# Local attention layers: scores and output products for two ticks at a time, and engine orders for even and odd slots

**Trace summary.** The page is one execution under the profiler, slowest core; times in us unless marked ns, Lnnn a source line. Parts: engine busy times, 40 slices in busy tenths (PEclk is TensorE's granted clock), DMA queues, the critical chain, the costliest instruction groups (busy, mean ns, idle before and its releaser), DMA issues.

```text
span 2530.1 us, 98074 instructions
## 1 busy us (share of the span) xinstructions
PE 2408.6 (95%) x36438; PEld 1706.8 (67%) x36442; DVE 1996.6 (79%) x4388; ACT 1882.4 (74%) x6630; POOL 1764.9 (70%) x1605
## 2 busy tenths in 40 slices
PE   7999888879999999999999999999999999899999
PEld 6888555546666666666666666666667666477874
DVE  5555699978888888888888888888888888655644
ACT  4777799868888888888888888888888888533323
POOL 2888887488888888888888888888888888222200
PEclk9999999989999999999999999999999999899999
DMA  4111210021112111211112111211111111100000
GB/s 123 15 15 16 51 14 13 10 85 36 33 34 66 38 36 33 59 42 42 33 41 59 42 33 34 64 38 39 33 54 47 41 33 34 33 1 1 1 1 17
DMA packets 177876, 91.06 MB, mean 36 GB/s; under 512 B 40974, under 2 KB 174328, under 8 KB 177408
## 3 DMA queue, kind: packets, MB, share of 16 engines
q1 hardware_dynamic: 168574, 80.42, 11.8%
q0 software_dynamic: 8192, 4.21, 1.5%
q10 hardware_dynamic: 642, 0.15, 0.0%
HBM read 30.57 MB, written 3.76 MB: 14 GB/s over the span
## 4 chain that ended last, share of the span: by engine, by line
PE 82%; DVE 9%; issue 5%; POOL 2%; ACT 1%; SPq 0%; DMA 0%; DVEq 0%; POOLq 0%; ACTq 0%
PE bank L1197 13%; PE bank L1214 9%; PE scores L1249 7%; PE bank L1260 7%; PE bank L1204 6%; PE scores L1231 6%; PE bank L1186 3%; PE bank L1292 3%; PE bank L1310 2%; PE bank L639 2%; PE bank L1301 2%; PE scores L1225 2%; DVE rg_prod L1011 2%; PE scores L671 2%; PE bank L1934 1%
## 5 line engine op out<-in xcount | busy, mean ns | idle before, releaser
L1636 POOL TENSOR_TENSOR rs<-ssc,neg_half 128x8 f32<-128x8 f32 x384 | 643.5, 1676 | 39.0 <-DVE ssc L1456 39.0
L1626 POOL TENSOR_TENSOR t_pair<-qn_pair,tabs 128x512 f32<-128x512 f32 x384 | 488.8, 1273 | 12.2 <-DVE qn_pair L1444 11.6
L1564 ACT ACTIVATE pr<-scores,negmax 128x64 f32<-128x64 f32 x1536 | 460.3, 311 | 48.8 <-DVE negmax L1464 23.8
L1616 POOL TENSOR_TENSOR pr<-pr,rec 128x256 f32<-128x256 f32 x384 | 235.1, 612 | 283.1 <-DVE rec L1436 283.1
L1197 PE MATMUL bank<-wqk,xs 128*128 128x512 f32 x768 | 403.8, 608 | 11.2 <-DVE qn_pair L1444 10.1
L1564 ACT ACTIVATION_READ_ACCUMULATOR pr<-scores,negmax 128x1 f32 x1536 | 311.3, 203 | 0.0
L1083 POOL DMA_INDIRECT rg_win<-rg_images,share_down x256 | 256.2, 1001 | 71.2 <-issue 54.9
L1452 DVE TENSOR_REDUCE ss<-sq 128x8 f32<-128x512 f32 x384 | 261.1, 680 | 33.3 <-ACT sq L1587 32.4
L1444 DVE TENSOR_TENSOR qn_pair<-bank,rs 128x512 f32<-128x512 f32 x384 | 257.4, 670 | 27.2 <-POOL rs L1636 27.0
L1555 ACT COPY vt<-bank 128x256 f32<-128x256 f32 x361 | 135.1, 374 | 188.4 <-issue 188.1
L1417 DVE TENSOR_TENSOR qr_pair<-t_pair 128x512 f32<-128x512 f32 x384 | 266.2, 693 | 0.3 <-issue 0.2
(11 more groups left out here) (313 smaller groups left out, 5498.8 us busy)
## 6 DMA issues: line engine op xcount, KB each, us to landing
rg_prod<-vt SPq DMA_DIRECT2D x1536, 32.0 KB, 1.9
wqk<-in_L_ffn_Wqkv SPq DMA_DIRECT2D x20, 256.0 KB, 2.9
rg_win<-rg_images,share_down POOLq DMA_INDIRECT x256
wv<-in_L_ffn_Wqkv SPq DMA_DIRECT2D x20, 128.0 KB, 2.3
wo<-in_L_ffn_Wo SPq DMA_DIRECT2D x20, 128.0 KB
w<-in_L_ffn_W SPq DMA_DIRECT2D x6, 341.0 KB
rg_images<-rg_prod SPq DMA_DIRECT2D x1, 1625.0 KB, 8.4
ZT<-in_x SPq DMA_DIRECT2D x4, 256.0 KB, 4.1
```

The costliest lines, as they stand in the source:

```text
L1564: ex = act.activation(pr[t % 2][:, h * BAND:(h + 1) * BAND], sl_ps[:, h // 2, h % 2 * BAND:(h % 2 + 1) * BAND], ACT.Exp, bias=negmax[t % 2 ...
L1626: pool.tensor_tensor(t2[t % 2][:, :].rearrange("p (i h f e) -> p i h f e", i=2, h=GH, f=2), qn[t % 2][:, :].rearrange("p (i h f e) -> p i ...
L1636: pool.tensor_tensor(rs[t % 2][:, :], ssc[t % 2][:, :], neg_half[:, 0:8], ALU.pow)\
```

**Timings so far.**

- time, median of 3 runs: 2529.63 us (2529.62 to 2531.93)
- the profiled execution: 2531.94 us, span 2530.1 us
- busy share of the span: PE 95%, PE weight loads 67%, VectorE 79%, ScalarE 74%, GpSimd 70%
- granted TensorE clock: 0.99 over the span, 1.00 from 640 to 2180 us
- from 640 to 2180 us, the local layers: PE busy 1509.3 of 1540 us, VectorE 1325.8, ScalarE 1273.4, GpSimd 1247.6
- ticks made from 900 to 1900 us: 231
- chain of work that ended last: PE 82%, VectorE 9%, issue 5%, GpSimd 2%, ScalarE 1%

**Reference program.**

```python
def attn_layer(x, Wqkv, qs, ksc, Wo):
    q, k, v = split_heads(x @ Wqkv)
    q, k = l2norm(q) * qs, l2norm(k) * ksc
    q, k = rotary(q), rotary(k)
    # each window of 32 queries sees its own and the previous window's keys, 64 in all
    sim = jnp.einsum('bhwie,bhwje->bhwij', bq, bk2) * 8.0
    attn = jax.nn.softmax(jnp.where(mask, -jnp.finfo(sim.dtype).max, sim), -1)
    return merge_heads(jnp.einsum('bhwij,bhwje->bhwie', attn, bv2)) @ Wo
...
for i in range(6):
    x = attn_layer(shift_tokens(x), ...) + x
    x = ffn_layer(shift_tokens(x), ...) + x      # layer norm, 128 -> 2 x 341, gelu gate, 341 -> 128
```

**Modification.** Two neighbouring ticks, an even and the next odd one, are scored together in an odd slot and their output products are made together in an odd slot four slots later; values and the feed-forward step stand between the two. The pair's outputs are copied by one ScalarE instruction and projected together in the next even slot. One VectorE instruction takes the row maxima of both ticks. The order of VectorE, ScalarE and GpSimd differs in even and odd slots, the exponentials of the even tick are split around the copy of the values, and the rotary terms, values, probabilities and projections come one to three slots later after a tick's start. More buffers lie between the stages: three for xs and qkT, four for the probabilities and the far values, six for the values. PSUM scores now hold two ticks, and TensorE waits once, ahead of the scores, until the last pair's exponentials and output copy are done. Left out below: functions that only became named pieces of the slot, and the loads of weights moved by a slot or two.

```diff
-L_QKV, L_ROPE, L_COS, L_SUM, L_TURN, L_SCORE, L_V, L_MOVE, L_EXP, L_PROB, L_PROJ = 1, 2, 3, 4, 5, 6, 5, 6, 7, 8, 9
+L_QKV, L_ROPE, L_COS, L_SUM, L_TURN, L_V, L_EXP, L_REC, L_PROB, L_PROJ = 1, 2, 3, 4, 5, 6, 8, 9, 10, 11
+L_SCORE, L_ATTEND, L_OUT = 7, 11, 12
...
-        sl_ps, ol_ps = scores[:, :, 0:P], scores[:, :, P:2 * P]
+        sl_ps = scores[:, :, 0:2 * P].rearrange("p r (i k) -> p r i k", i=2)
+        ol_ps = scores[:, :, 2 * P:4 * P].rearrange("p c (i n) -> p c i n", i=2)
...
+        qkT_local = qkT + [e_spare[:, 13 * F:14 * F]]
+        vt_local = [v[:, :] for v in vt] + [e_spare[:, 14 * F + i * GV:14 * F + (i + 1) * GV] for i in range(2)]
+        pr_local = [pr[i % 2][:, i // 2 * GB:(i // 2 + 1) * GB] for i in range(4)]
...
-                    near, far = vt[t % 3], vx[t % 2]
+                    near, far = vt_local[t % 6], vx[t % 4]
                     sp.wait_ge(a.v_moved, TICKS + t + 1)
-                    sp.wait_ge(a.o_ready, TICKS + t - 1)
+                    if t >= 4:
+                        sp.wait_ge(a.o_ready, TICKS + t - 3)
...
-        def projections(u, place):
-
-            for t in range(max(u - L_PROJ - 2, 0), u - L_PROJ + 1):
-                step = (t + L_PROJ - FFN_FIRST) % FFN_EVERY if t + L_PROJ >= FFN_FIRST else 2
-                to, where = LATER.get(step, (step, 2))
-                if live(t) and (t + L_PROJ + to - step, where) == (u, place):
-                    yield t
+        def pair_at(u, lag):
+
+            return (u - lag, u - lag + 1) if (u - lag) % 2 == 0 and live(u - lag) else None
+
+        def through(t):
+
+            return TICKS + min(max(t, 0), LOCAL)
...
-            def score(t, u):
-                pe.wait_ge(a.qkT_moved, TICKS + t + 1)
-                pe.wait_ge(a.exp_ready, TICKS + t)
-                if live(u - 1 - L_PROB):
-                    pe.wait_ge(a.oT_moved, TICKS + u - L_PROB)
-                st = qkT[t % 2]
+            def score(pair_, u):
+                pe.wait_ge(a.qkT_moved, TICKS + pair_[1] + 1)
                 for r in range(2):
-                    pe.matmul(sl_ps[:, r, :].rearrange("p (a k) -> p a k", a=2), ident16[:, :],
-                              over(local_mask[:, :], [P, 2, BAND], 1), start=True, stop=False, skip_group_check=True)
-                for pair in range(2):
-                    for key, lo in BLOCKS:
+                    pe.matmul(sl_ps[:, r, :, :].rearrange("p i (a k) -> p (i a) k", a=2), ident16[:, :],
+                              over(local_mask[:, :], [P, 4, BAND], 1), start=True, stop=False, skip_group_check=True)
+                for t in pair_:
+                    st = qkT_local[t % 3]
+                    for pair in range(2):
+                        for key, lo in BLOCKS:
+                            for r in range(2):
+                                row = slice(r * HD, (r + 1) * HD)
+                                mm = pe.matmul(sl_ps[lo:lo + WINDOW, r, t % 2, pair * BAND:(pair + 1) * BAND],
+                                               st[row, pair * P + lo:pair * P + lo + WINDOW],
+                                               st[row, (2 + pair) * P + key:(2 + pair) * P + key + BAND],
+                                               start=False, stop=True, skip_group_check=True)
+                mm.then_inc(a.sc_ready, 2)
+
+            def attend(pair_):
+                pe.wait_ge(a.pT_moved, TICKS + pair_[1] + 1)
+                for t in pair_:
+                    pe.wait_ge(a.v_spread[t % 2], 64 * (t // 2 + 1))
+                    for k, (_, lo, hi) in enumerate(SPANS):
                         for r in range(2):
-                            row = slice(r * HD, (r + 1) * HD)
-                            mm = pe.matmul(sl_ps[lo:lo + WINDOW, r, pair * BAND:(pair + 1) * BAND],
-                                           st[row, pair * P + lo:pair * P + lo + WINDOW],
-                                           st[row, (2 + pair) * P + key:(2 + pair) * P + key + BAND],
-                                           start=False, stop=True, skip_group_check=True)
-                mm.then_inc(a.sc_ready, 1)
-
-            def attend(t, u):
-                pe.wait_ge(a.pT_moved, TICKS + t + 1)
-                pe.wait_ge(a.v_spread[t % 2], 64 * (t // 2 + 1))
-                pe.wait_ge(a.oT_moved, TICKS + t)
-                if live(u - L_EXP):
-                    pe.wait_ge(a.exp_ready, TICKS + u - L_EXP + 1)
-                for k, (_, lo, hi) in enumerate(SPANS):
-                    for r in range(2):
-                        for pair in range(2):
-                            row = slice(pair * HD, (pair + 1) * HD)
-                            at = SLOT_V[k][pair] * P + r * HD
-                            values = vt[t % 3] if k == 2 * pair else vx[t % 2]
-                            mm = pe.matmul(ol_ps[r * HD:(r + 1) * HD, pair, lo:hi], values[row, at:at + HD],
-                                           pT[t % 2][row, r * P + lo:r * P + hi],
-                                           start=True, stop=True, skip_group_check=True)
-                mm.then_inc(a.o_ready, 1)
+                            for pair in range(2):
+                                row = slice(pair * HD, (pair + 1) * HD)
+                                at = SLOT_V[k][pair] * P + r * HD
+                                values = vt_local[t % 6] if k == 2 * pair else vx[t % 4]
+                                mm = pe.matmul(ol_ps[r * HD:(r + 1) * HD, pair, t % 2, lo:hi], values[row, at:at + HD],
+                                               pT[t % 2][row, r * P + lo:r * P + hi],
+                                               start=True, stop=True, skip_group_check=True)
+                mm.then_inc(a.o_ready, 2)
+
+            def clear(u):
+                if pair_at(u, L_SCORE) or pair_at(u, L_ATTEND):
+                    pe.wait_ge(a.exp_ready, through(u - L_SCORE))
+                    pe.wait_ge(a.oT_moved, through(u - L_ATTEND))
...
-            def slot(u):
-                if live(u - L_QKV):
-                    queries(u - L_QKV)
-                if live(u - L_PROB):
-                    turn_probs(u - L_PROB, u)
-                for t in projections(u, 0):
-                    project(t)
-                if live(u - L_TURN):
-                    turn_queries(u - L_TURN)
-                for t in projections(u, 1):
-                    project(t)
+            def feed_forward(u):
                 c, step = ffn_step(u)
                 if c is not None:
                     ffn(c, step)
                 c = ffn_last(u)
                 if c is not None:
                     down(c, 2)
+
+            def slot(u):
+                if live(u - L_PROB):
+                    turn_probs(u - L_PROB, u)
+                if live(u - L_QKV):
+                    queries(u - L_QKV)
+                if live(u - L_TURN):
+                    turn_queries(u - L_TURN)
+                clear(u)
+                if pair_at(u, L_SCORE):
+                    score(pair_at(u, L_SCORE), u)
                 if live(u - L_V):
                     values(u - L_V)
-                if live(u - L_SCORE):
-                    score(u - L_SCORE, u)
-                if live(u - L_PROB):
-                    attend(u - L_PROB, u)
-                for t in projections(u, 2):
+                feed_forward(u)
+                if pair_at(u, L_ATTEND):
+                    attend(pair_at(u, L_ATTEND))
+                for t in pair_at(u, L_OUT) or ():
                     project(t)
...
-            def maximum(t, u):
-                if live(t):
-                    dve.wait_ge(a.sc_ready, TICKS + t + 1)
-                    if live(u - L_PROB):
-                        dve.wait_ge(a.o_ready, TICKS + u - L_PROB + 1)
-                    dve.wait_ge(a.exp_ready, TICKS + t - 1)
-                    dve.tensor_reduce(negmax[t % 2][:, :].rearrange("p (r a) -> p r a", r=2),
-                                      sl_ps.rearrange("p r (a k) -> p r a k", a=2), AX.X, ALU.max, negate=True)\
-                        .then_inc(a.negmax_ready, 1)
+            def maximum(u):
+                scored = pair_at(u, L_SCORE)
+                if scored:
+                    dve.wait_ge(a.sc_ready, TICKS + scored[1] + 1)
+                    dve.wait_ge(a.oT_moved, through(u - L_ATTEND + 2))
+                    dve.wait_ge(a.exp_ready, TICKS + scored[0])
+                    dve.tensor_reduce(negmax_pair[:, :].rearrange("p (r i a) -> p r (i a)", r=2, i=2),
+                                      sl_ps.rearrange("p r i (a k) -> p r (i a) k", a=2), AX.X, ALU.max, negate=True)\
+                        .then_inc(a.negmax_ready, 2)
...
+            def even_slot(u):
+                cosines(u - L_COS)
+                if bursts(u - 1):
+                    pT_copy(u - L_PROB)
+                inverse(u - L_REC)
+                turned(u - L_SUM)
+                feed_forward(u)
+                maximum(u - 1)
+                summed(u - L_QKV)
```

(170 more changed lines are left out.)

38 lines of the change are left out of this document (13 added, 25 removed).

**Forecast.** The prediction took TensorE to bound the local layers. Pairing's 38 us plus 11 us of hidden wait, less 8 us for pipeline fill and drain and 5 us at the gate, gave 36 us less: 2494 us, range 2445 to 2548 us.

**After the run.** New time over old: 1.0046, so close to no change.

The changed kernel takes 2542.86 us (2539.51 to 2547.76), the kernel before 2530.35 us in the same comparison: a ratio of 1.0046, 95% interval 1.0036 to 1.0057. It is slower by half a per cent, where 2494 us had been forecast.

The account below looks back on a forecast made before the run.

Parts of the forecast that it names:

- its term for TensorE's waits: Local layers: 11 us saved on the wait ahead of the scores, 5 us allowed for new waits at the single gate.
- TensorE bounds the local layers: From 640 to 2180 us TensorE is busy 1509 of 1540 us, at 4.33 us a tick.
- Paired scores and outputs save 0.1 us a tick: Score and output products: each group is entered once in two ticks, saving 38 us over 384 ticks.
- the projection, which the prediction had held constant: TensorE's projection, 0.64 us in the chain of waits, was claimed to stay as it was.
- The wait in the slot behind the Gelu: Ahead of the scores once in 16 slots, about 22 us over the layers; deeper buffers hide about half, 11 us.
- 5 us of waits at the gate ahead of the scores: New single gate, where TensorE needs four exponentials that ScalarE starts only in that slot: 5 us lost.
- Two more slots, 8 us: Filling and draining the deeper pipeline: two more slots, at most 4.33 us each, cost 8 us.
- The way to the other side: Uneven slots: TensorE waits for ScalarE or VectorE, 0.4 us in 192 odd slots, 77 us; about 2571 us; slower 0.22.

**Why the prediction was wrong.**

The step of the prediction that failed is its term for TensorE's waits. It had the one known wait shrink by 11 us and allowed 5 us for new ones at the gate ahead of the scores, so 6 us less waiting in all. Measured were 31 us more waiting in 304 of the 384 ticks, about 39 us over all of them by proportion, and none of it at that gate. That is 45 of the 49 us between the forecast of 2494 us and the 2542.9 us measured. The other terms came out near: TensorE's work fell by 24 us in 304 ticks, 31 us by proportion where 38 had been forecast, and the deeper pipeline costs 9 us at the end where 8 had been.

The main cause of the change being slower than the kernel before, and not level with it, was in VectorE's order. In the slot with the Gelu VectorE adds the rotary terms behind a copy that it makes only there, so that the addition starts under GpSimd's sines and lasts 1.67 us, not 0.66; TensorE waits 0.92 us for the values' copy behind it. With the addition and the copy exchanged, and nothing else, the changed kernel took 2528.9 us, not 2542.9, a ratio to the kernel before of 0.9992 (0.9983 to 1.0002). The larger part of the miss, the 35 us from there to the forecast, is shown only in pieces, told below.

Point by point, with the slots numbered by the step of the feed-forward chain, 0 to 15, where 10 has the Gelu and the even ones make the scores:

- *TensorE bounds the local layers.* Right for the kernel before (982 of 1000 us busy), but read as if its margin to the others were safe. In the slots with little feed-forward work it isn't: without waits a pair of slots 4 and 5 would take TensorE about 7.0 us, and GpSimd's instructions of such a pair sum to 8.8 us (two powers 3.7 us, two sines 2.6 us, two scalings 1.5 us, the layer norm's power 1.0 us, by their means). The pair took 8.3 us, and GpSimd had next to no idle time from slot 5 until slot 8. TensorE's wait of 1.1 us ahead of slot 6, 21.1 us in 304 ticks and the largest of all, is for the last scaling in this row of work.
- *Paired scores and outputs save 0.1 us a tick, 38 us over 384 ticks.* All of TensorE's work fell by 0.08 us a tick, so the sum came near, but in part by luck. Pairing the outputs saved 0.065 us a tick (two ticks took 0.83 us where two single groups took 0.96) and pairing the mask's products 0.05 (0.31 where they took 0.41); the scores gained nothing (0.79 us for two, 0.38 before for one), and the products ahead of the outputs cost 0.065 more. That leaves 0.04 us a tick, less than half of what was forecast. The rest came from the projection, which the prediction had held constant: 0.89 us for eight instructions, where four took 0.45 to 0.55 us, about 0.08 us a tick, of which the transpose of the probabilities gave 0.05 back in its new place (0.27 us, not 0.22). The Trainium skill, TensorEngine Tiling (Array Packing), Key Properties, says that a change of tiling mode drains TensorE. The traces agree in kind: right ahead of the output products' 64 x 64 tiles the values took 0.63 us, not 0.43, and a feed-forward product 0.95, not 0.86. Before the change the outputs came behind the scores' tiles; now they come behind full-size products, and the price is paid there.
- *The wait in the slot behind the Gelu, 22 us over the layers, shrinks by half.* The wait ahead of the scores went wholly, but the term is wrong in sign: 31.5 us in 304 ticks stand ahead of the two next transposes of probabilities, where 18.0 us stood. It was laid to the Gelu's load on ScalarE, and for the kernel before that holds: with the Gelu replaced by a copy and the powers by multiplications it gained 28 us and the wait fell to 4.1 us in 304 ticks, where with the multiplications alone it had stayed at 18.0. In the changed kernel the same edit gained 8 us and left the two waits at 35 us in 304 ticks. The copies that VectorE takes over for the Gelu are enough to make them: without a Gelu, but with the powers, and without that taking over, the changed kernel took 2507.6 us, 35 us less than as it was, and the two waits fell to 1.1 us (7.8 us stand elsewhere in slot 11 instead). The kernel before took 2507.6 us as well with that edit, 23 us less. The Gelu has its part all the same: once VectorE's addition and copy were exchanged, 19.2 us of waits ahead of slot 12 remained. Of these, 5.5 us are two single waits behind VectorE's work on the type weights, which stand in the changed kernel as well; the rest stand, in that trace, behind the Gelu, its table load and the output copy on ScalarE.
- *5 us of waits at the gate ahead of the scores.* The place was wrong as well as the size. The gate cost nothing that the trace shows; the waits came at the other end of the slot, for hand-overs that the prediction did not look at: scaled probabilities (29.6 us in 304 ticks) and the copied values (23.0 us).
- *Two more slots, 8 us.* Right: 9 us, between the last query product and the last projection.
- *The way to the other side, 0.4 us in each odd slot.* Right in kind, wrong in place and size: three waits of 0.7 to 1.1 us in 16 slots, 0.1 us a tick more than before.
- What was missing wholly: that a new order of VectorE against GpSimd changes how long their instructions take. In the changed kernel the power took 1.86 us in the mean (1.67 before), the scaling 0.75 (0.61), VectorE's cosines 0.75 (0.68), the addition 0.72 (0.69). A power that started under a cosine or an addition took 2.05 us in the mean, one that did not 1.64; a scaling 0.97 and 0.61. Together GpSimd was busy 73 us more in 1000. The Trainium skill, SBUF — State Buffer, section SBUF: two separate sides, offers a reason: a VectorE instruction with two SBUF inputs and a GpSimd instruction that reads SBUF need the same pair of ports, and whichever starts first holds it to its end. By that rule the addition that starts under the sines should wait for their end, and the trace agrees: it ended 0.56 us after them. It does not hold for the power: in the kernel before 467 of VectorE's cosines and additions started under one and took 0.68 us as ever; there the measurement decides.

What stays open: no run relieved GpSimd in slots 4 to 6 alone. With multiplications for the powers the wait ahead of slot 6 fell from 21.1 to 9.1 us in 304 ticks, so GpSimd's load there has a part in it, and the rest was then ScalarE's copy of the values, made behind two exponentials. Nor did a run take the Gelu away with VectorE's order mended, so how much of the 19.2 us ahead of slot 12 would go with it is not shown.

**What to carry to other kernels.**

When a pipelined kernel's bound engine is given less work, add up the work of the others for the lightest slots, not over the whole stage: that is where the engine, now faster, meets them. When an order is changed, list which two-input VectorE instructions will start while GpSimd works on wide operands, and which GpSimd instructions will start under them, because here such a meeting made one of the two up to 1 us longer; a copy put in front of an addition was enough. A stage that hands over in the slot before its use has no slack for slots of another kind, so look first at hand-overs one slot long in the slot that is treated apart.

**What the runs showed of the hardware that was not expected.**

- A 128x512 two-input VectorE addition that started 0.15 us into a 128x512 GpSimd product took 1.67 us and not 0.66; one that started under GpSimd's 128x8 power was not delayed, 0.66 to 0.68 us. The other way round GpSimd's 128x8 power grew from 1.64 to 2.05 us and its 128x256 product from 0.61 to 0.97 us.
- With multiplications for powers GpSimd was busy 2.7 us a tick in the changed kernel (3.9 before the edit) and 2.1 in the kernel before (3.5), and the time changed by only 6 and 10 us.
- Eight projection instructions in a row cost 0.11 us each, four in a row 0.11 to 0.14 us.
